# An inverse transform in four-byte matmuls on two halves of the rows

## The diff under test

`g` and `y` are made in float32 without a split. A channel's modes lie on 64 partitions. Two matmuls make `g`, one for each half of the 260 columns: each has 64 rows, and they write to the two halves of the PSUM partitions. `y` takes two matmuls of 64 rows, one for each channel, which read the lower and the upper 64 partitions of `g`. The 16 rows of the strip are made for two channels at once, into two PSUM banks. VectorE no longer makes the low part of `g` or of the modes. The matrix of the inverse transform is chosen by TensorE's program, whose loop over turns is written out for two turns and all their steps.

```diff
-        ew_hi = sb("ew_hi", [P, 2, WB], F32R)
-        ew_lo = sb("ew_lo", [P, 2, WB], F32R)
-        eh_hi = sb("eh_hi", [P, BLOCKS * P + STRIP], F32R)
-        eh_lo = sb("eh_lo", [P, BLOCKS * P + STRIP], F32R)
+        ew_t = sb("ew_t", [RI, 2, WB])
+        eh_t = sb("eh_t", [P, (BLOCKS + 1) * P])
...
-                    for v in range(2):
-                        dve.wait_ge(modes_hi, 2 * s + v + 1)
-                        alone(dve, passed)
-                        ins = V.tensor_tensor(of_part(split[RI:P, :, :, v], s), mx[:, :, v],
-                                              of_part(split[0:RI, :, :, v], s).bitcast(F32), ALU.subtract)
-                    ins.then_inc(modes_lo, 1)
-
+                    dve.wait_ge(back_used, (s + 1) * TB)
+                    alone(dve, passed)
...
-        g_t = sb("g_t", [P, 2, GROUPS, WB, GROUP], F32R, at=gr)
-        stage = sb("stage", [P, SLOTS, 2, 2 * MODES], F32R, at=gr)
+        g_t = sb("g_t", [P, 2, GROUPS, HWB, GROUP], at=gr)
+        ys = sb("ys", [P, GROUPS, WB, GROUP], at=gr)
+        stage = sb("stage", [RI, SLOTS, 2 * MODES], at=gr)
...
+        def turns_by_half(engine, turn):
...
+            turn(0, 0, 0)
+            with engine.Fori(0, B // 2 - 1) as i:
+                turn(i * 2 + 1, 0, 1)
+                turn(i * 2 + 2, 0, 0)
...
-                def make_g(m, dst, modes):
...
-                    half = [t[:, bass.ds(m // B % 2, 1), :].rearrange("r h w -> r (h w)") for t in (ew_lo, ew_hi)]
-                    T.matmul(dst, modes, half[0], start=True, stop=False)
-                    T.matmul(dst, modes, half[1], start=False, stop=True).then_inc(g_ps, 1)
+                def make_g(dst, modes, half):
...
+                    for part in range(2):
+                        last = T.matmul(dst[part * RI:(part + 1) * RI, 0:HWB], modes,
+                                        ew_t[:, half, part * HWB:(part + 1) * HWB], start=True, stop=True)
+                    last.then_inc(g_ps, 1)
...
-                def inverse_h(dst, rhs, cols):
-
-                    T.matmul(dst, eh_lo[:, cols], rhs, start=True, stop=False)
-                    return T.matmul(dst, eh_hi[:, cols], rhs, start=False, stop=True)
...
+                def inverse_h(dst, part, rhs, block):
+
+                    return T.matmul(dst, eh_t[part * RI:(part + 1) * RI, block * P:(block + 1) * P], rhs,
+                                    start=True, stop=True)
+
+                def put_aside(n, i, odd):
+
+                    need(pe, strip_copied, SLOTS * (n * ROUNDS + i))
+                    pe.wait_ge(g_made, (n + 1) * C + (SLOTS * i if spreads(n) else 0))
                     alone(pe, passed)
...
+                    for part, dst in enumerate((mps, sps)):
+                        last = inverse_h(dst[:, 0:WB], part, g_half(odd, i, part), BLOCKS)
+                    last.then_inc(strip_done, 1)
...
                     for part in range(2):
-                        last = inverse_h(yps[:, part, 0:WB], g_half(s.turn % 2, s.g, part),
-                                         slice(s.block * P, (s.block + 1) * P))
+                        last = inverse_h(yps[:, part, 0:WB], part, g_half(odd, s.g, part), s.block)
                     last.then_inc(y_done, 1)
...
-                        if asides(n, j):
-                            put_aside(n, i, j // 2)
-                    steps(pe, n, emit)
-
-                turns(pe, turn)
+                        if asides(n, j) and j == 0:
+                            put_aside(n, i, odd)
+                    steps(pe, n, emit, written_out=True)
+
+                turns_by_half(pe, turn)
...
-                def high(m, group, ch, src):
+                def keep_g(m, group, ch, src):
...
-                    A.activation(g_row(slice(0, P), m % 2, group, ch), src, ACT.Copy).then_inc(g_hi, 1)
+                    A.activation(g_row(m % 2, group, ch), src, ACT.Copy).then_inc(g_made, 1)
...
-                def low(m, group, ch, src):
-
-                    dve.wait_ge(g_hi, m * C + group * GROUP + ch + 1)
-                    dst = g_row(slice(RI, P), m % 2, group, ch)
-                    V.tensor_tensor(dst, src[RI:P], dst.bitcast(F32), ALU.subtract).then_inc(g_lo, 1)
-
```

More of the change, by code:

```diff
@@ L51 @@
 WB = WIN + 2
+HWB = WB // 2
 PAIRS = WB - 1
@@ L93, in tables @@
     ew = np.stack([left, right], 1)
-    ew = np.tile(ew, (2, 1, 1))
     both = np.tile(np.concatenate([cos, -sin], 1).T / N, (2, 1))
-    eh = np.concatenate([both[:, r0:r0 + P] for r0 in ROW0] + [both[:, STRIP0:]], 1)
+    eh = np.concatenate([both[:, r0:r0 + P] for r0 in ROW0] + [both[:, STRIP0:], np.zeros((P, P - STRIP))], 1)
     pool = sum(np.eye(H, k=d) for d in (-1, 0, 1))
@@ L155, in spectral_gradient_kernel @@
             forward_pass(nc, sb, ps, sem, x, w_modes, tab, fh_t, fw_t, ident, ones, onerow, owner, ws_t, wt, xs, ag, eps_t)
-            modes_pass(nc, sb, ps, sem, od, tab, ident, ones, onerow, owner, ws_t, wt, xs, ag, ew_hi, ew_lo,
-                       eh_hi, eh_lo, hmat, mean1, gscale, strip_mean, strip_scale)
-        gradient_pass(nc, sb, ps, sem, x, out, od, strip_y, ew_hi, ew_lo, eh_hi, eh_lo, hmat, mean1, gscale,
+            modes_pass(nc, sb, ps, sem, od, tab, ident, ones, onerow, owner, ws_t, wt, xs, ag, ew_t, eh_t, hmat, mean1, gscale, strip_mean, strip_scale)
+        gradient_pass(nc, sb, ps, sem, x, out, od, strip_y, ew_t, eh_t, hmat, mean1, gscale,
                       strip_mean, strip_scale, eps_t)
@@ L323, in _, with modes_pass @@
                 rolled(dve, B, image)
-def modes_pass(nc, sb, ps, sem, od, tab, ident, ones, onerow, owner, ws_t, wt, xs, ag, ew_hi, ew_lo,
-               eh_hi, eh_lo, hmat, mean1, gscale, strip_mean, strip_scale):
+def modes_pass(nc, sb, ps, sem, od, tab, ident, ones, onerow, owner, ws_t, wt, xs, ag, ew_t, eh_t, hmat, mean1, gscale, strip_mean, strip_scale):
     with ExitStack() as mod:
-        split = sb("split", [P, B, C, 2, MODES], F32R, at=mod)
+        modes = sb("modes", [RI, B, C, 2, MODES], at=mod)
         mx = sb("mx", [RI, B, 2, 4, C], at=mod)
@@ L342, in modes_pass @@
         dc = sb("dc", [1, B, C], at=mod)
-        dc_parts = sb("dc_parts", [1, 2, B, C], F32R, at=mod)
         r0c = sb("r0c", [RI, B, C], at=mod)
@@ L356, in modes_pass @@
         my = sb("my", [1, BG], at=mod)
-        ew_raw = sb("ew_raw", [P, 2, WB], at=mod)
-        eh_raw = sb("eh_raw", [P, BLOCKS * P + STRIP], at=mod)
         hm_raw = sb("hm_raw", [P, 3, 2, P], at=mod)
@@ L366, in modes_pass @@
         roots_in, roots = sem("roots_in"), sem("roots")
-        raw_in, tables_hi = sem("raw_in"), sem("tables_hi")
+        raw_in = sem("raw_in")
         sx_done, wst_done, xt_ps, xt_done = sem("sx_done"), sem("wst_done"), sem("xt_ps"), sem("xt_done")
@@ L370, in modes_pass @@
         back, back_used = sem("back"), sem("back_used")
-        modes_hi, modes_lo, mx_used = sem("modes_hi"), sem("modes_lo"), sem("mx_used")
+        modes_kept, mx_used = sem("modes_kept"), sem("mx_used")
         patched, stored = sem("modes_patched"), sem("modes_stored")
@@ L432, in _ @@
                 scaled(0)
-                dve.wait_ge(tables_hi, 1)
-                V.tensor_tensor(eh_lo[:], eh_raw[:], eh_hi[:].bitcast(F32), ALU.subtract)
-                V.tensor_tensor(ew_lo[:], ew_raw[:], ew_hi[:].bitcast(F32), ALU.subtract)
                 def part(s, last=False):
@@ L491, in _ @@
                                             ALU.mult, ALU.add))
-                then(V.tensor_copy(dc_parts[:, 0], dc[:]))
-                V.tensor_tensor(dc_parts[:, 1], dc[:], dc_parts[:, 0].bitcast(F32), ALU.subtract).then_inc(patched, 1)
+                dve.sem_inc(patched, 1)
                 inverse_root(r0, v1, 2)
@@ L511, in _ @@
                 act.wait_ge(raw_in, 16 * 3)
-                A.activation(eh_hi[:], eh_raw[:], ACT.Copy)
-                A.activation(ew_hi[:], ew_raw[:], ACT.Copy).then_inc(tables_hi, 1)
                 for v, (i, scale) in enumerate([(0, 1.0), (0, -1.0), (1, 1.0), (1, 2.0)]):
@@ L543, in part @@
                     for v in range(2):
-                        A.activation(of_part(split[0:RI, :, :, v], s), mx[:, :, v], ACT.Copy).then_inc(modes_hi, 1)
+                        A.activation(of_part(modes[:, :, :, v], s), mx[:, :, v], ACT.Copy).then_inc(modes_kept, 1)
                 parts(act, part)
@@ L608, in _, with gradient_pass @@
             def _(sp):
-                for t, name in ((eh_raw, "eh"), (ew_raw, "ew"), (hm_raw, "hm")):
+                for t, name in ((eh_t, "eh"), (ew_t, "ew"), (hm_raw, "hm")):
                     sp.dma_start(t[:], tab[name]).then_inc(raw_in, 16)
-                sp.wait_ge(modes_lo, PARTS)
+                sp.wait_ge(modes_kept, 2 * PARTS)
                 for b in range(B):
-                    sp.dma_start(od[b], split[:, b].rearrange("r d v p -> r (d v p)").bitcast(F32)).then_inc(stored, 16)
+                    sp.dma_start(od[b], modes[:, b].rearrange("r d v p -> r (d v p)")).then_inc(stored, 16)
```

(130 more changed lines are left out.)

## The program it belongs to

```python
# x: (8, 512, 512, 32) float32, W: (32, 32, 32, 32)
def layer0(x, W):                      # x + spectral convolution of the group-normed x
    xf = rfft2(gn(x), axes=(1, 2))
    low = xf[:, :32, :32, :]
    out_low = einsum('bxyc,xycd->bxyd', low, W)
    return x + irfft2(pad(out_low), s=(512, 512), axes=(1, 2))
def layer1(x):                         # x + magnitude of the Sobel gradient
    p = avg_pool3_same(gn(x))
    return x + sqrt(depthwise3(p, kx)**2 + depthwise3(p, ky)**2 + 1e-6)
# gn: 16 groups of two channels; the result is layer1(layer0(x))
```

## The kernel as it stood

| | before |
|---|---|
| profiled execution | 4824.51 us |
| its span | 4822.8 us |
| granted TensorE clock, mean | 0.969 |
| TensorE busy | 4431.0 us (92%) |
| VectorE busy | 4381.1 us (91%) |
| ScalarE busy | 2936.5 us (61%) |
| chain that ended last: TensorE | 73% |
| of that, gradient matmuls | 58% |
| of that, matmuls for `y` | 5% and 5% |

### Profiler output for the unedited kernel

One profiled execution on the slowest core, in us unless ns is written; L12 is line 12 of the kernel. 1 busy time (PEld: TensorE's weight loads), 2 busy tenths in 40 slices (PEclk: granted clock), 3 DMA queues, 4 the chain that ended last, 5 costly groups with the idle time before them and its releaser, 6 DMA issues.

```text
span 4822.8 us, 92360 instructions
## 1 busy us (share of the span) xinstructions
PE 4431.0 (92%) x23882; PEld 3396.0 (70%) x23882; DVE 4381.1 (91%) x8076; ACT 2936.5 (61%) x4554; POOL 829.2 (17%) x1427
## 2 busy tenths in 40 slices
PE   5888886369999999999999999999999999999984
PEld 2333333258888888888888888888888888888863
DVE  6999997569999999999999999999999999999984
ACT  1221213447777777777777777777777777777763
POOL 2000000012222222222222222222222222222100
PEclk9999997579999999999999999999999999999997
DMA  9999993044554444445454444454544444455465
GB/s 323 364 371 355 367 367 128 0 165 159 167 171 164 158 150 150 150 154 171 163 173 157 150 150 150 155 170 161 176 156 149 150 150 155 164 169 173 181 145 91
DMA packets 143873, 882.87 MB, mean 183 GB/s; under 512 B 25633, under 2 KB 34274, under 8 KB 109570
## 3 DMA queue, kind: packets, MB, share of 16 engines
q1 hardware_dynamic: 110306, 836.42, 49.7%
q0 software_dynamic: 33344, 44.37, 3.7%
HBM read 595.35 MB, written 285.35 MB: 183 GB/s over the span
## 4 chain that ended last, share of the span: by engine, by line
PE 73%; DMA 3%; issue 1%; DVE 1%; ACT 0%; SPq 0%; DVEq 0%; POOL 0%; ACTq 0%; POOLq 0%
PE gps L958 58%; PE yps L926 5%; PE yps L927 5%; DMA xb<-x_dram 2%; PE mps L912 1%; PE mps L913 1%; PE mps L927 1%; PE mps L926 1%; DMA out_dram<-xb 1%; DMA stage<-mixed_modes 1%; DVE x L1072 0%; DMA g_t<-mixed_modes 0%; DVE ssum L1093 0%; DVE xb L1100 0%; ACT g_t L999 0%
## 5 line engine op out<-in xcount | busy, mean ns | idle before, releaser
L958 PE MATMUL gps<-plo,hmat 128*128 128x512 f32 x6336 | 2514.0, 397 | 47.6 <-DVE plo L1080 42.7
L958 PE MATMUL gps<-phi,hmat 128*128 128x512 f32 x6336 | 2502.8, 395 | 0.0
L958 PEld LDWEIGHTS gps<-plo,hmat 128*128 128x128 f32 x6336 | 1196.9, 189 | 300.3 <-DVE plo L1080 50.3
L958 PEld LDWEIGHTS gps<-phi,hmat 128*128 128x128 f32 x6336 | 1196.8, 189 | 235.2
L1030 ACT ACTIVATE phi<-pr 128x518 fp32r<-128x518 f32 x1056 | 674.8, 639 | 1019.2 <-PE gps L958 630.8
L1024 ACT ACTIVATE sq<-gps 128x1024 f32<-128x1024 f32 x1056 | 1062.7, 1006 | 0.0
L1016 ACT ACTIVATE mag<-ssum,eps_t,gscale 128x512 f32<-128x512 f32 x1024 | 824.6, 805 | 57.5 <-issue 51.4
L1072 DVE TENSOR_TENSOR x<-xb,yps 128x520 f32<-128x520 f32 x1024 | 708.2, 692 | 63.3 <-issue 35.7
L1100 DVE SCALAR_TENSOR_TENSOR xb<-x,mean,mag 128x512 f32<-128x512 f32 x1024 | 763.2, 745 | 0.0
L1093 DVE TENSOR_TENSOR ssum<-sq 128x512 f32<-128x512 f32 x1056 | 722.2, 684 | 9.7 <-ACT sq L1024 9.5
L1080 DVE TENSOR_TENSOR plo<-pr,phi 128x518 fp32r<-128x518 f32 x1056 | 729.6, 691 | 0.9 <-ACT phi L1030 0.9
(11 more groups left out here) (115 smaller groups left out, 2500.2 us busy)
## 6 DMA issues: line engine op xcount, KB each, us to landing
xa<-x_dram SPq DMA_DIRECT2D x128, 2048.0 KB, 11.0
out_dram<-xb SPq DMA_DIRECT2D x128, 1792.0 KB
xb<-x_dram SPq DMA_DIRECT2D x64, 2080.0 KB, 10.7
xb<-x_dram SPq DMA_DIRECT2D x64, 2048.0 KB, 14.0
stage<-mixed_modes POOLq DMA_DIRECT2D x482, 64.0 KB, 2.9
out_dram<-xb SPq DMA_DIRECT2D x96, 192.0 KB
strip_y<-aside POOLq DMA_DIRECT2D x512, 16.2 KB, 2.9
g_t<-strip_y SPq DMA_DIRECT2D x2, 4160.0 KB, 30.6
```

Source lines behind the costliest of these rows:

```text
L958: last = T.matmul(gps[s.two][:, d], hmat[:, s.variant, m], part[:, s.two, w * GROUP:(w + HALF) * GROUP], start=(i == 0), stop=(i == len(to ...
```

## Timing with the edit

The edit cost 8.7% of the run time.

The changed kernel takes 5237.19 us, the median of four runs (5234.53 to 5240.94), against 4821.47 us before: a ratio of 1.0865, 95% interval 1.0846 to 1.0884. It is 416 us slower; the range forecast was 4,700 to 5,050 us.

A forecast was written before the change was run, and what follows sets the result against it. The prediction took TensorE to bound the kernel from 1,130 us on. Its steps' 10 to 60 us less and 15 us from the modes summed to about 45 us less: 4,775 us, range 4,700 to 5,050.

The forecast's parts named there:

- TensorE bounds the third pass: From 1,130 us on TensorE binds, busy 1986.50 of 2,000 us, VectorE 1890.57; only TensorE's 3.5 us step moves the end.
- VectorE's relief is off the path: What VectorE loses in the gradient was claimed not to move the end; no time was counted for it.
- Two 64-row float32 matmuls run side by side: On TensorE, a side-by-side pair of 260 columns takes 0.47 us, or 0.44 us if it hides wholly in one's time.
- The rival of pairs that do not overlap at all: Pairs on row halves run without overlap on TensorE: 0.54 us more a step, ending near 5,300 us; chance 0.1.
- `y`, `g` and the strip take 10 to 60 us less in float32: In TensorE's step these matmuls fall from 0.72 us to 0.66 to 0.71 us, 10 to 60 us less over 1,024 steps.
- The modes gain 15 us: Before the third pass the modes lose VectorE's splitting, 22.6 us in the recorded form; 15 us was counted as gain.
- the sum put the changes of form at nothing: The sum, about 45 us less, held no cost for TensorE changing between 128-row and 64-row matmuls.
- The rival's own price: TensorE waits out the tail, 0.16 us, twice a step: 330 us more, about 5,100 us; chance 0.3, in part or whole.

## Review

### Why the prediction was wrong

The main cause is the cost of changing the form of the matmul. Between the twelve full-row gradient matmuls of a step, TensorE now goes to 64-row matmuls for `y` and back, and in every second step also through the 64 x 64 tiles of `g`: 2.5 changes a step. With those changes taken out of the changed kernel (still float32, the same columns streamed, but over all 128 rows, and `g` in one matmul) it took 4773.44 us instead of 5237.19: 464 us, or 0.45 us a step, 0.18 us a change. The other way round, two such changes put into the kernel before by one small 64-row matmul per step made it 5236.3 us, where the same matmul over 128 rows made it 4920.17: 0.15 us a change.

Point by point:

- **TensorE bounds the third pass (the one that makes the output), and VectorE's relief is off the path: right.** VectorE's busy time between 2,500 and 4,500 us fell from 1890.57 to 1605.92 us, and the kernel became slower; VectorE waited 424.3 us for `y` between 2,000 and 4,500 us.
- **Two 64-row float32 matmuls run side by side: right.** The records of a pair start 0.01 us apart, and within a run of pairs of the same form the next two records come after 0.22 us, the time of one. The Trainium skill's page "TensorEngine Tiling (Array Packing)", section Key Properties, says that different tiles can load and multiply in parallel; the trace agrees, with these numbers. The rival of pairs that do not overlap at all was mis-added and played no part: by the prediction's own prices (0.45 us for each of a pair, three pairs in two steps) they cost 1.35 us a step, 0.63 and not 0.54 us more than the 0.72 before.
- **`y`, `g` and the strip take 10 to 60 us less in float32 than in two float32r parts: borne out in the ordinary steps, and lost again elsewhere.** (The lower end of their cost is 0.45 and not 0.44 us for a pair, 0.885 x 260 / 512, which makes it 10 to 50 us.) Without the changes of form the ordinary step took 0.04 us less than before, some 38 us in 1,024 steps. Yet from the first to the last addition of `y` to x it took 3618.1 us, against 3617.0 before. Once in each turn ScalarE stood idle for 5.1 to 5.9 us, where it was 2.5 to 2.8 before, so that TensorE waited up to 4.0 us for ScalarE's squares and, in most turns, ran its next matmuls at a granted clock of 0.50; the steps' excess over their medians rose from 38 to 77 us. The changed kernel has the same wait. The prediction had no term for it, and its cause is open.
- **The modes gain 15 us: mis-sized.** The first addition of `y` came 43 us earlier, 978.0 instead of 1021.2 us. Before, VectorE's sixteen subtractions there took 30.1 us, after waits of 63.0 us for ScalarE's high parts (the prediction went by twelve of the sixteen, 22.6 us); now the subtractions are gone, and VectorE's waits for ScalarE at this place are 45.5 us. That the forecast of 4,775 us lies within 2 us of the kernel without changes of form is therefore luck in the parts: the modes gave some 28 us more than forecast, and the steps none of the 30 us counted for them.
- **The step that failed: the sum put the changes of form at nothing.** That TensorE waits out the last matmul's tail at every change between 128-row and 64-row matmuls was named as a rival, at 0.3; the sum behind 4,775 us had no term for it. The profile before had no ground for that: it showed full-row matmuls beside narrow ones (16 weight columns) without a gap, but none that changes the number of rows between full-row matmuls. Measured, the changes cost 0.45 us a step. The Trainium skill's page "TensorEngine Tiling (Array Packing)", section Key Properties, says that changing the tiling mode drains TensorE; the runs agree in that each change cost 0.15 to 0.21 us, and do not show that a drain is all of it.
- **The rival's own price was too low: about 5,100 us for 5,237.** Its price of a change, 0.16 us, was near (0.15, 0.18 and 0.21 us in three comparisons), but it counted only two changes a step and not 2.5. `g` and `y` differ in form too: making only `g` over full rows took half a change per step away and 109 us.

Two other explanations fell. A change of type costs little by itself: one small 128-row float32 matmul more in each step of the kernel before, between float32r ones, took 105 us more than the same matmul in float32r, 0.10 us a step, near the time of its second record. And TensorE's written-out program is unchanged but for the matmuls in the kernel over full rows that took 4773.44 us; whether it has to do with the wait once in a turn is not shown.

What the runs do not split: how much of a change is waiting for the last matmul to leave the array, and how much is the load that can't be hidden behind it. The trace of the changed kernel shows both. The load for `y` begins 0.32 us after the start of the last gradient matmul instead of being done by then, and the load for the gradient begins only with the matmul itself. Nor do they split how much of the 109 us belongs to the change from `g` to `y` and how much to `g`'s own matmuls, which with 130 columns in 64 x 64 tiles are short; that `y` takes 0.63 us behind `g` and 0.53 us behind the strip, which has its own form, speaks for the change.

### What to carry to other kernels

A side-by-side pair of 64-row matmuls costs what one costs, but only inside a run of matmuls of the same form. Count the changes of form per step, those between two kinds of small tiles too, price each at the 0.15 to 0.2 us measured here, and compare with what the pair saves: here a pair of 260 columns has 0.44 us of streaming and its two changes cost nearly as much again. Where the pair can't be put beside others of its form, as the strip's are beside `y`'s, matmuls over full rows between full-row neighbours were the better choice here, if there is a way to fill the rows. And when a change takes work off one engine, look also for a wait that comes once in a turn: sums and medians of ordinary steps do not show it.

### What the runs showed of the hardware

- One matmul of 64 rows and 64 columns per step, in float32r, slowed the whole kernel from 4820.07 to 5236.3 us, as much as the whole change did; over 128 rows it cost 100 us.
- Two full-row float32 matmuls of 65 columns cost more than one of 130: as two, `g` took 0.39 us, as one 0.22 us, and the kernel went from 4890.66 to 4773.44 us. That their weight loads set the pace fits and is not shown apart.
- One 128-row matmul of 64 columns per step took 105 us more in float32 between float32r neighbours than in float32r, 0.10 us a step, about its second record: the change of type cost at most that (one run each).
- After TensorE had been idle for 3.79 us in the kernel over full rows, its granted clock was 0.50, and its matmuls of 512 columns started 0.43 us apart instead of 0.23.
